# Hashed attention: another order of work within a step, on all engines

### What is the reference?

```python
def _L3_attn_ref(x, Wq, Wk, Wv, Wo, bo, planes_T, protos_T, logit_temp):
    ...
    Q, K, V = (heads(Wq), heads(Wk), heads(Wv))
    scale = jnp.clip(jnp.exp(logit_temp), 0.01, 20.0)
    projK = jnp.einsum('bhtd,dp->bhtp', K, planes_T).reshape(Bx, H, Tx, l_tables, k_bits)
    logitsK = jnp.einsum('bhtlk,kr->bhtlr', jnp.tanh(projK) / scale, protos_T)
    probsK = jax.nn.softmax(logitsK, axis=-1).reshape(Bx, H, Tx, s)
    bucket_K = jnp.einsum('bhts,bhtd->bhsd', probsK, K)
    bucket_V = jnp.einsum('bhts,bhtd->bhsd', probsK, V)
    scores = jnp.einsum('bhtd,bhsd->bhts', Q, bucket_K) / jnp.sqrt(jnp.float32(dim))
    attn = jax.nn.softmax(scores, axis=-1)
    out = jnp.einsum('bhts,bhsd->bhtd', attn, bucket_V)
    out = out.transpose(0, 2, 1, 3).reshape(Bx, Tx, D)
    return out @ Wo.T + bo
```

### What was edited?

The same instructions are issued, in another order within a step. On TensorE the logits of this step's unit come first instead of last, the small transposes, the weighing and the bucket sums come next, and the work that borrows banks 0 and 1 comes last; the attended heads are turned ahead of the bucket sums. VectorE and ScalarE lower and exponentiate the unit of this step instead of that of the last one; VectorE still sums the unit of the last step. The attended heads are divided one step earlier (step 1 instead of 2). The tile of units has six buffers instead of five, the tile of values four instead of five.

```diff
@@ -1228,7 +1228,7 @@
     ROUNDS = tuple(tuple((r, e, QUADS[2 * part + e][r]) for e in range(2) for r in range(4)) for part in range(2))
     U_BANK, O_BANK, MISC = 4, 6, 7
     SCALE = float(DH) ** -0.5
-    UNITS, PROBS, VALUES, KEYS = 5, 3, 5, 3
+    UNITS, PROBS, VALUES, KEYS = 6, 3, 4, 3
     sections = [(n, step) for n in range(-4, SEQS + 5) for step in range(4)]
     is_seq = lambda n: 0 <= n < SEQS
     group_at = lambda n: n // 2 if n % 2 == 0 and 0 <= n < SEQS else None
@@ -1248,6 +1248,16 @@
             entries.append((("q",) + query_at(n, step), range(4)))
         if keys_at(n, step):
             entries.append((("k",) + keys_at(n, step), range(4)))
+        if step == 0 and is_seq(n + 1):
+            misc.append(("keys", n + 1))
+        if step == 3 and is_seq(n - 2):
+            misc.append(("att", n - 2))
+        if step == 0 and is_seq(n - 1):
+            misc.append(("shift", n - 1))
+        if step == 1 and is_seq(n - 2):
+            misc.append(("o", n - 2))
+        if step == 3 and is_seq(n + 2):
+            misc.append(("sums", n + 2))
         if kv_at(n, step) is not None:
             entries.append((("kv", kv_at(n, step), 0), range(2)))
         if project_at(n, step) is not None:
@@ -1258,16 +1268,6 @@
             entries.append((("hash", hash_at(n, step), 0), range(2)))
         if (n, step) in turn_at:
             entries.append((("turn", turn_at[n, step], 0), range(1)))
-        if step == 0 and is_seq(n + 1):
-            misc.append(("keys", n + 1))
-        if step == 0 and is_seq(n - 1):
-            misc.append(("shift", n - 1))
-        if step == 1 and is_seq(n - 2):
-            misc.append(("o", n - 2))
-        if step == 3 and is_seq(n + 2):
-            misc.append(("sums", n + 2))
-        if step == 3 and is_seq(n - 2):
-            misc.append(("att", n - 2))
     before, holder = {}, {}
     for entry, banks in entries:
         for b in banks:
@@ -1598,10 +1598,27 @@
                     last.then_inc(frame.turned, 1)
 
                 for n, step in sections:
+                    unit = unit_at(n, step)
+                    if unit is not None:
+                        logits(unit)
                     if query_at(n, step):
                         query_scores(*query_at(n, step))
                     if keys_at(n, step):
                         key_scores(*keys_at(n, step))
+                    if step == 0 and is_seq(n + 1):
+                        turn_keys(n + 1)
+                    if step == 3 and is_seq(n - 2):
+                        turn_att(n - 2)
+                    if step == 0 and is_seq(n - 2):
+                        weigh(n - 2)
+                    if step == 0 and is_seq(n - 1):
+                        turn_shift(n - 1)
+                    if step == 1 and is_seq(n - 2):
+                        turn_o(n - 2)
+                    if step in (1, 2) and is_seq(n + 2):
+                        sum_buckets(n + 2, step - 1)
+                    if step == 3 and is_seq(n + 2):
+                        turn_sums(n + 2)
                     if kv_at(n, step) is not None:
                         keys_values(kv_at(n, step))
                     if project_at(n, step) is not None:
@@ -1612,22 +1629,6 @@
                         hashes(hash_at(n, step))
                     if (n, step) in turn_at:
                         turn(turn_at[n, step])
-                    if step == 0 and is_seq(n + 1):
-                        turn_keys(n + 1)
-                    if step == 0 and is_seq(n - 2):
-                        weigh(n - 2)
-                    if step == 0 and is_seq(n - 1):
-                        turn_shift(n - 1)
-                    if step == 1 and is_seq(n - 2):
-                        turn_o(n - 2)
-                    if step in (1, 2) and is_seq(n + 2):
-                        sum_buckets(n + 2, step - 1)
-                    if step == 3 and is_seq(n + 2):
-                        turn_sums(n + 2)
-                    if step == 3 and is_seq(n - 2):
-                        turn_att(n - 2)
-                    if unit_at(n, step) is not None:
-                        logits(unit_at(n, step))
 
             @block.scalar
             def _(act):
@@ -1708,12 +1709,20 @@
                 for n, step in sections:
                     if step == 1 and is_seq(n - 2):
                         weighed_out(n - 2)
+                    if step == 0 and is_seq(n + 1):
+                        keys_copy(n + 1)
+                    if step == 3 and is_seq(n - 2):
+                        att_copy(n - 2)
                     if keys_at(n, step):
                         exps(*keys_at(n, step), 0)
-                    if unit_last(n, step) is not None:
-                        corner_exps(unit_last(n, step))
+                    if unit_at(n, step) is not None:
+                        corner_exps(unit_at(n, step))
                     if keys_at(n, step):
                         exps(*keys_at(n, step), 1)
+                    if step == 0 and is_seq(n - 1):
+                        shift_copy(n - 1)
+                    if step == 2 and is_seq(n + 2):
+                        sums_copy(n + 2)
                     if kv_at(n, step) is not None:
                         values_copy(kv_at(n, step))
                     if project_at(n, step) is not None:
@@ -1722,14 +1731,6 @@
                         hash_tanh(hash_at(n, step))
                     if (n, step) in turn_at:
                         store(turn_at[n, step])
-                    if step == 0 and is_seq(n + 1):
-                        keys_copy(n + 1)
-                    if step == 0 and is_seq(n - 1):
-                        shift_copy(n - 1)
-                    if step == 2 and is_seq(n + 2):
-                        sums_copy(n + 2)
-                    if step == 3 and is_seq(n - 2):
-                        att_copy(n - 2)
                 for u in range(2):
                     act.wait_ge(x_stored[u], 32 * (groups // 2))
 
@@ -1838,21 +1839,21 @@
                     last.then_inc(frame.norm_done, 1)
 
                 for n, step in sections:
-                    if unit_last(n, step) is not None:
-                        corner_max(unit_last(n, step))
+                    if unit_at(n, step) is not None:
+                        corner_max(unit_at(n, step))
                     if query_at(n, step):
                         for b in range(4):
                             maxima(*query_at(n, step), b)
                     if step == 2 and is_seq(n):
                         shifts(n)
-                    if step == 2 and is_seq(n - 2):
-                        attended(n - 2)
                     if unit_last(n, step) is not None:
                         corner_sums(unit_last(n, step))
+                    if step == 1 and is_seq(n - 2):
+                        attended(n - 2)
+                    if step == 3 and is_seq(n + 2):
+                        buckets_out(n + 2)
                     if kv_at(n, step) is not None:
                         values_copy(kv_at(n, step))
-                    if step == 3 and is_seq(n + 2):
-                        buckets_out(n + 2)
                     if (n, step) in output_at:
                         residual(output_at[n, step])
                     if (n, step - 1) in output_at:
```

### Where does the old version spend its time?

The page is one execution under the profiler, slowest core; times in us unless marked ns, Lnnn a source line. Parts: engine busy times, 40 slices in busy tenths (PEclk is TensorE's granted clock), DMA queues, the critical chain, the costliest instruction groups (busy, mean ns, idle before and its releaser), DMA issues. The chain is left out here.

```text
span 2977.8 us, 52352 instructions
## 1 busy us (share of the span) xinstructions
PE 2258.0 (76%) x20816; PEld 1768.6 (59%) x20816; DVE 1524.7 (51%) x3567; ACT 864.1 (29%) x1360; POOL 524.9 (18%) x763
## 2 busy tenths in 40 slices
PE   4787877999959899798896665076677677658887
PEld 2555556778746666587785544044555555447666
DVE  3555533444444444355664544933777777632333
ACT  1333332322313333332332110022233333334443
POOL 1444430000021121000000000611333333300000
PEclk7999997999979999799998666588777777879999
DMA  3000000000010000000001010321000000000000
GB/s 112 6 23 23 20 19 29 29 22 21 21 68 6 30 23 23 36 15 29 28 14 67 29 42 28 120 78 57 4 8 15 15 15 12 15 36 11 22 21 18
DMA packets 48402, 90.20 MB, mean 30 GB/s; under 512 B 6849, under 2 KB 12492, under 8 KB 47183
## 3 DMA queue, kind: packets, MB, share of 16 engines
q1 hardware_dynamic: 27854, 55.97, 5.3%
q10 hardware_dynamic: 20352, 31.46, 2.9%
HBM read 22.41 MB, written 2.10 MB: 8 GB/s over the span
## 5 line engine op out<-in xcount | busy, mean ns | idle before, releaser
L1131 DVE TENSOR_REDUCE a_smax<-bank 128x2 f32<-128x320 f32 (+2 forms) x512 | 232.3, 517 | 227.4 <-PE bank L867 227.4
L485 DVE TENSOR_TENSOR m_hid<-m_silu,bank 128x512 f32<-128x512 f32 x256 | 175.9, 687 | 289.1 <-PE bank L344 255.9
L352 PE MATMUL bank<-wide,m_hid 128*128 128x128 f32 x2048 | 282.8, 283 | 54.1 <-DVE m_hid L485 54.0
L352 PEld LDWEIGHTS bank<-wide,m_hid 128*128 128x128 f32 x2048 | 272.8, 197 | 82.9 <-DVE m_hid L485 64.9
L402 ACT ACTIVATE m_silu<-bank 128x512 f32<-128x512 f32 x256 | 153.0, 598 | 493.8 <-PE bank L344 493.7
L1021 ACT ACTIVATE a_prob<-bank 128x768 f32<-128x768 f32 (+1 forms) x256 | 179.9, 754 | 370.4 <-PE bank L902 370.3
L174 POOL TENSOR_TENSOR var_eps<-meanvar,eps 128x4 f32<-128x4 f32 x40 | 7.9, 198 | 1347.3 <-DVE meanvar L154 1347.3
L342 PE MATMUL bank<-m_x_hi,m_w_hi 128*128 128x512 f32 x512 | 230.6, 450 | 1.6 <-DVE m_x_lo L426 1.6
L343 PE MATMUL bank<-m_x_lo,m_w_hi 128*128 128x512 f32 x512 | 209.3, 409 | 0.0
L344 PE MATMUL bank<-m_x_hi,m_w_lo 128*128 128x512 f32 x512 | 208.1, 406 | 0.0
L1370 POOL TENSOR_TENSOR a_corner<-a_corner,a_csum 128x1024 f32<-128x1024 f32 x64 | 123.6, 1931 | 356.0 <-DVE a_csum L1782 356.0
(11 more groups left out here) (372 smaller groups left out, 4679.7 us busy)
## 6 DMA issues: line engine op xcount, KB each, us to landing
xg<-x_feat SPq DMA_DIRECT2D x64, 256.0 KB, 2.3
xr<-x_tok SPq DMA_DIRECT2D x64, 256.0 KB, 2.3
x_tok<-xn ACTq DMA_DIRECT2D x56, 256.0 KB, 2.4
x_feat<-xnf ACTq DMA_DIRECT2D x56, 256.0 KB, 2.4
wide<-in_m_w SPq DMA_DIRECT2D x6, 1024.0 KB, 6.9
f_wst<-in_f_up SPq DMA_DIRECT2D x9, 512.0 KB, 4.0
f_wst<-in_f_down SPq DMA_DIRECT2D x9, 512.0 KB, 5.0
wide<-in_f_h SPq DMA_DIRECT2D x2, 1024.0 KB, 7.7
```

What stands on the lines that cost most here:

```text
L352: last = pe.matmul(bank[:, DOWN + e % 2, t * P:(t + 1) * P], hid[:, f % 2, t * P:(t + 1) * P], w2[:, f, :], start=(f % FT == 0 and t == 0) ...
L485: dve.tensor_tensor(hid[:, f % 2, :], silu[:, f % 2, :], bank[:, UP3 + f % 2, :], ALU.mult).then_inc(hid_done, 1)
L1131: last = dve.tensor_reduce(smax[:, s, qt, h:h + 5:4], bank[:, b:b + 2, c:c + keys], AX_X, ALU.max)
```

### How fast was the old version?

| what | before |
|---|---|
| time, median of 3 runs | 2984.08 us (2983.6 to 2993.24) |
| time of the profiled execution | 2979.48 us |
| its span | 2977.8 us |
| TensorE (PE) busy | 2258.0 us, 76% |
| VectorE (DVE) busy | 1524.7 us, 51% |
| ScalarE (ACT) busy | 864.1 us, 29% |
| GpSimd (POOL) busy | 524.9 us, 18% |

### What was expected?

The prediction took the order of work in hashed attention, with VectorE and TensorE waiting for each other, as the bound. Half of VectorE's 83.2 + 35.3 = 118.5 us waits, some 60 us, gave 2984 - 60 = 2924 us, range 2890 to 2960.

### What happened to the run time?

Change in run time: -3.4%.

| what | before | after |
|---|---|---|
| time, median of 4 runs each | 2987.44 us (2983.6 to 2993.24) | 2882.59 us (2873.66 to 2895.09) |
| ratio of the runs, 95% interval | | 0.9659 [0.9635, 0.9684] |
| span of the profiled execution | 2977.8 us | 2871.9 us |
| VectorE busy in all | 1524.7 us | 1518.2 us |
| TensorE busy in all, 20816 matmuls | 2258.0 us | 2219.4 us |

The instructions are the same, so the time comes out of waits and of shorter matmuls, and all of it out of the one stage: the first 2031 us of both traces have nearly the same busy times (TensorE 1566.91 us before, 1568.64 after), and so have the last 311.9 us (261.12 us before, 261.43 after). What lies between took 634.9 us before and 529.0 after.

What follows compares the result with a forecast made beforehand.

Steps and rivals of the forecast that it cites:

- VectorE and TensorE wait for each other in turn: Hashed attention stage: the two engines wait alternately, and what they wait for is order.
- no engine was full: Hashed attention, typical 67 us window: VectorE busy 48.09 us, TensorE 46.74, TensorE's clock granted at 0.78.
- summing the last unit takes away nearly all of the wait for exponentials: VectorE in hashed attention: summing the last unit instead of this one removes nearly all of 35.3 us.
- turning heads need not wait for the bucket copy: TensorE in hashed attention: waits 39.2 us to turn heads behind a bucket copy that they don't need.
- half is recovered, some 60 us: VectorE's waits for logits and exponentials, 83.2 + 35.3 = 118.5 us: half was estimated to come back.
- The first reason: Hashed attention: projections and hashes still stand between the maxima and the next step's logits; no size given.
- The second reason: Hashed attention: the copy of the projected values still holds VectorE; no size given.
- The third: Hashed attention: VectorE and TensorE both have work for some 70% of the time, so not all comes back.
- The rival: Borrowed banks last: VectorE waits at each for a nearly 4 us projection, 16 sequences, about 3004 us; slower: chance 0.05.

### Why was the prediction right in direction and too small in size?

The main cause of the measured outcome is order: VectorE no longer waits for what other engines could have done earlier. Its wait for unit logits fell from 90.0 to 23.1 us in the stage and that for the exponential of its own unit from 42.0 to nothing, 108.9 us together against a measured gain of some 102 to 105. Its other waits nearly cancel: the division of the heads waits 18.8 us longer and the residual sum 10.5 us less. All its idle time in the stage fell from 218.3 us (634.9 - 416.64 busy) to 117.0 (529.0 - 412.04 busy). Each half was shown by itself: with only the units moved one step ahead the kernel took 2943.39 us, by the ratio 41 less, and with only the turns, the heads and the borrowed banks reordered 2915.8 us, by the ratio 63 less.

- That VectorE and TensorE wait for each other in turn, and that no engine was full, was right. VectorE was busy 48.09 of 67 us and is busy 61.86 now.
- That summing the last unit takes away nearly all of the wait for exponentials was right, and it was worth about its full size, not a share: the wait went from 42.0 us to none, and the part alone gained 41 us.
- That turning heads need not wait for the bucket copy was right. With the heads divided a step later and turned behind the bucket sums again, that wait stands at 53.4 us and the changed kernel loses 29 us.
- The step that failed was the size: "I estimate that half is recovered, some 60 us". In the steady part of the stage the two waits of VectorE fell from 118.5 us to 16.1, and in the whole stage from 132.0 to 23.1, so more than four fifths came back. The half was not worked out from any row. The prediction gave three reasons for it, and none of them holds back that much.
- The first reason was that projections and hashes still stand between the maxima and the next logits. They do, and their length matters, but the prediction put no price on it, and the one length that it names, nearly 4 us for a key and value projection, belongs to a granted clock of 0.50. Behind other matmuls that projection ran at 1.00 and took 1.89 us; a hash took 1.97 instead of 3.39. During these two VectorE had work of its own for 0.90 and 1.94 us. With this work issued twice in the changed kernel, which makes it 124.0 us long (63.6 in the changed kernel, 99.5 before), 29 us of the gain were lost. So the shorter length explains at most 29 of the 42 to 45 us by which the gain exceeds the forecast, and by proportion some 17. What makes the rest wasn't tested by itself.
- The second reason, that copying the projected values still holds VectorE, was a small matter: it waited 5.2 us for them before and 5.4 after.
- The third, that both engines have work for some 70% of the time, does not limit a gain. It left room for VectorE to reach 92% of a window.
- The rival, which gave 3004 us, was that VectorE waits at each borrowed bank for a projection of nearly 4 us. Its sum does not come out: 16 times 3.75 us are 60 us and bring the time back to 2984; the 20 us more have no row, and the stage has eight such projections, not sixteen. VectorE waited 5.4 us for them in the whole stage. The mechanism is there: with the projections and hashes made twice that wait grew to 16.3 us, and with the wait for logits it cost 29 us.

### What carries over to other kernels?

When two engines wait for each other, list each wait with what it is really for, and ask whether the work behind it needs the thing waited for; two parts that remove different waits can add up, as 41 and 63 us did here. Before pricing work that will move, look at the granted clock under which it was timed: matmuls behind a wait may show the length of the lower clock, and a reordering that removes the wait may shorten them (634 to 379 ns for the median matmul of the hashes). An early turn also needs its copy early on the engine that frees the shared bank: with the copy behind the exponentials, one kind of turn waited 41.0 us in all for the copy of another. And what moves earlier may wait for its own input: the heads, divided a step earlier, waited 24.4 us instead of 5.6.

### What did the runs show of the hardware that was not expected?

The granted clock followed the order of the program: the same eight projection matmuls were granted 0.50 behind a wait of 1.57 us and 1.00 behind a weighing. A wait alone does not decide it, though; these are a hash of the kernel before and one of the kernel after, in the timelines:

```profile
2311.65 3.39 PE L1444 MATMUL bank<-xg,a_wkp 128*128 128x256 f32 x8 [2.58 <-DVE a_smax L1798]
```

```profile
2294.76 1.97 PE L1444 MATMUL bank<-xg,a_wkp 128*128 128x256 f32 x8 [2.21 <-DVE a_smax L1799]
```

Both stand behind a wait of more than 2 us, and the first was granted 0.57, the second 1.00. And the kernel with the highest granted clock in the windows from 2234 to 2435 us, 0.97 with the projections and hashes made twice, was slower than the changed kernel at 0.90 to 0.92: the clock shortens work on the path, but TensorE's activity alone is no gain.
